# Small maps fetched to 88 partitions and interpolated there, test features scaled on ScalarE and GpSimd

## The chip, the cores and the metric

The kernel runs on one core of a Trainium2 chip. The metric is device time in microseconds (us), the median of several runs. A profiled execution of the same program gives the rows that are shown here; an engine is called by its name in the profile: PE is TensorE (matmuls), DVE is VectorE, ACT is ScalarE, POOL is GpSimd, SP is SyncE, which issues the DMAs.

## The reference

```python
NMEM, NSEQ, C, WF, HF = (30, 16, 256, 22, 22)
WL, HL = (88, 88)
tr = tr / jnp.sqrt(jnp.einsum('bij,bij->bj', tr, tr))[:, None, :]
te = te / jnp.sqrt(jnp.einsum('bij,bij->bj', te, te))[:, None, :]
sim = jnp.einsum('bij,bik->bjk', te, tr)
sim = sim.reshape(nseq, p2, nmem, p2).transpose(2, 0, 1, 3)
labels_down = _bilinear(train_labels, (wf, hf)).reshape(nmem, nseq, p2)
p = jax.nn.softmax(softmax_temp * sim, axis=3)
pmt_down = jnp.einsum('mnij,mnj->mni', p, labels_down).reshape(nmem, nseq, wf, hf)
pmt = _bilinear(pmt_down, (wl, hl))
mean = jnp.mean(pmt, axis=0, keepdims=True)
std = jnp.std(pmt, axis=0, ddof=1, keepdims=True)
certainty = jnp.exp(ALPHA / (1.0 + std ** 2) - ALPHA)
return certainty * mean + test_scores
```

For each of 16 sequences, 30 memory frames give 30 small maps of 22x22 (a softmax of similarities, 484x484 for each frame, times the labels). The maps are enlarged four times in each direction to 88x88, and their mean and spread over the 30 frames give the output.

## The kernel before

There is one loop over pairs of sequences (8 passes). A sequence is 30 slots, one for each memory frame, and six slots make a body, so a sequence has five. The text writes (i, u) for body i and slot u of a sequence, as the code does. In one slot the frame that is being scored goes through this:

- SP fetches a frame 20 slots ahead (raw_all), and, four and two slots ahead, the inverse norms and the labels, spread over the partitions (rkb, labb).
- ACT squares a frame 16 slots ahead (L363), POOL adds its two channel halves (L458), and PE sums them over the channels once in a body, at u = 2 (L714). DVE takes the inverse root in eleven small steps at u = 3 to 5 (L568 to L580).
- POOL scales a frame three slots ahead (L464), ACT rounds one two slots ahead to the float format of the matmuls (L370, hi), and DVE subtracts to get the rest (L585, lo).
- PE computes the scores in four groups of 121 rows, six matmuls each (L730), into six PSUM banks in turn. ACT takes the exponential of a group in place (L382) and DVE multiplies it with the labels and sums (L611). PE may write a bank again once the DVE sum of the group six before has read it.

Each engine works strictly in the order of its program; the hand-written place (i, u) of each step is that order. Around this stream, once in a sequence n, two side chains run.

The first is the small maps. At (0, 1) DVE makes the quotients of the sequence before, takes their mean over the frames off (the mean is kept as a 31st value), and SP writes them to DRAM (quotd) at (0, 2). SP then fetches them again ten times, two DMAs at each of five slots, as five groups of 22 partitions: a map beside itself, and beside its neighbour to the right, below, across and diagonally (tiles one and other, neighbours). POOL multiplies the two (pair_up, L481, at (2, 0)), DVE sums over the frames (sum_up, L640, at (2, 1)), and three matmuls with a constant matrix up turn 22 rows into 88 (lay_lines, L740, right behind the norm matmuls of (2, 2)). ACT copies them out of PSUM (even, L395), and POOL weighs, adds and finishes (L494 to L515).

The second is the test features of the sequence to come. ACT squares them at (1, 0), PE sums them at (1, 2), DVE multiplies them with temperature and inverse norm in four pieces of 242 columns (scale_test, L592), two pieces at the end of (2, 4) and two at the end of (2, 5). ACT rounds the product (round_test, L390) at the end of (3, 0), and POOL takes the rest at (3, 1) (rest_test, L474). PE needs both when the next sequence begins.

A prologue does the same for the first frames before the first score, and an epilogue finishes the last maps after the last one.

## Time and profile before

| what | value |
|---|---|
| median of 3 runs | 2769.64 us (2769.06 to 2769.81) |
| the profiled execution's own time | 2770.78 us |
| its span, first to last instruction | 2769.0 us |
| busy share of the span: PE, DVE, ACT, POOL | 97%, 89%, 76%, 71% |
| chain that ended last: PE L730, DVE L592 | 81%, 2% |

The profile's page gives the busy time of each engine and the chain of work that ended last, followed back from the last instruction. The trace gives the same chain in order of time, the instructions of each engine in a window with what ended the idle time before them, and groups of instructions with their mean duration. Matmuls overlap, so their durations of 0.38 us are not the steps of PE: the starts are.

### The profile page before, as it was taken

The page shows a single profiled execution, that of the slowest core. Times are in us where ns is not written, and L with a number is a line of the kernel's source. Part 1 is how long each engine was busy: PE and PEld are TensorE (multiplying, and loading weights), DVE is VectorE, ACT ScalarE, POOL GpSimd, SP SyncE. Part 2 cuts the span into 40 slices and gives each one's busy share as a digit, 9 for nine tenths or more (in the row PEclk, how much of TensorE's full clock was granted, in tenths as well). Part 3 has the DMA queues.
Part 4 walks back from the last instruction along what each step waited for, and adds up shares of the span by engine and source line. Part 5 has one row for each costly group of instructions (what it writes and reads, how often), then busy time and mean ns, then how long its engine had stood idle before and what let it go on. Part 6 is the DMA issues. An engine that isn't in the chain of part 4 may idle for free.

```text
span 2769.0 us, 59766 instructions
## 1 busy us (share of the span) xinstructions
PE 2684.9 (97%) x15694; PEld 2204.8 (80%) x15694; DVE 2470.3 (89%) x5463; ACT 2104.3 (76%) x4887; POOL 1963.1 (71%) x1216
## 2 busy tenths in 40 slices
PE   3999999999999999999999999999999999999996
PEld 2888888888888888888888888888888888888885
DVE  3998998999989998899989989899899998999896
ACT  4777777777777777777777777777777777777775
POOL 5676766767677676776767667676776767777675
PEclk9999999999999999999999999999999999999998
DMA  6766667676666766677666676766667676776764
GB/s 224 195 187 195 176 181 211 181 196 178 187 184 179 194 183 198 177 202 196 188 190 180 185 203 182 197 178 188 181 180 193 187 196 177 198 201 186 194 178 129
DMA packets 245972, 520.08 MB, mean 188 GB/s; under 512 B 40808, under 2 KB 175696, under 8 KB 245561
## 3 DMA queue, kind: packets, MB, share of 16 engines
q1 hardware_dynamic: 245561, 515.55, 66.9%
q8 instruction: 143, 2.34, 0.4%
q14 instruction: 268, 2.20, 0.3%
HBM read 511.93 MB, written 3.51 MB: 186 GB/s over the span
## 4 chain that ended last, share of the span: by engine, by line
PE 85%; issue 6%; DVE 4%; POOL 2%; DMA 1%; ACT 1%; DVEq 0%; SPq 0%; POOLq 0%; ACTq 0%
PE banks L730 81%; PE banks L714 4%; DVE te_both L592 2%; POOL tsc_all L464 1%; DVE junk L611 1%; ACT hi_all L370 1%; DMA labd<-lab_down 1%; DMA raw_all<-L_conv_train_labels 0%; DVE lo_all L585 0%; PE banks L740 0%; DVE banks L576 0%; DMA rkb<-rkd 0%; DVE num L611 0%; ACT banks L382 0%; DVEq L609 0%
## 5 line engine op out<-in xcount | busy, mean ns | idle before, releaser
L382 ACT ACTIVATE banks<-banks 121x484 f32<-121x484 f32 x1920 | 1078.8, 562 | 577.0 <-PE banks L730 573.4
L730 PE MATMUL banks<-hi_all,te_hi 128*121 128x484 f32 x3840 | 1478.3, 385 | 34.9 <-POOL te_lo L474 22.5
L730 PE MATMUL banks<-lo_all,te_hi 128*121 128x484 f32 x3840 | 1471.5, 383 | 0.0
L611 DVE CUSTOM_DVE_ANT_0 junk<-banks,labb 121x484 bf16<-121x484 f32 x1920 | 1231.0, 654 | 180.1 <-ACT banks L382 142.1
L458 POOL TENSOR_TENSOR sumsq<-sq_all 128x484 f32<-128x484 f32 x496 | 627.3, 1265 | 759.4 <-ACT sq_all L363 736.2
L730 PE MATMUL banks<-hi_all,te_lo 128*121 128x484 f32 x3840 | 1152.1, 381 | 0.0
L464 POOL TENSOR_TENSOR tsc_all<-raw_all,rkb 128x968 f32<-128x968 f32 x483 | 1141.9, 2364 | 10.1 <-DMA rkb<-rkd 10.1
L585 DVE TENSOR_TENSOR lo_all<-tsc_all,hi_all 128x968 fp32r<-128x968 f32 x482 | 861.6, 1788 | 57.7 <-ACT hi_all L370 53.4
L730 PEld LDWEIGHTS banks<-hi_all,te_hi 128*121 128x121 f32 x3840 | 700.6, 182 | 199.4 <-issue 44.7
L730 PEld LDWEIGHTS banks<-hi_all,te_lo 128*121 128x121 f32 x3840 | 700.9, 183 | 144.6
L730 PEld LDWEIGHTS banks<-lo_all,te_hi 128*121 128x121 f32 x3840 | 701.0, 183 | 139.1
L363 ACT ACTIVATE sq_all<-raw_all 128x968 f32<-128x968 f32 x496 | 497.9, 1004 | 8.6 <-DMA raw_all<-L_conv_train_feats 8.6
L370 ACT CAST hi_all<-tsc_all 128x968 fp32r<-128x968 f32 x482 | 478.3, 992 | 0.0
L382 ACT ACTIVATION_READ_ACCUMULATOR banks<-banks 121x1 f32 x1920 | 364.3, 190 | 0.0
L611 DVE DVE_READ_ACCUMULATOR2_ANT num<- 121x1 f32 x1920 | 155.6, 81 | 0.0
L592 DVE SCALAR_TENSOR_TENSOR te_both<-te_both,tempc,te_rkb 128x242 f32<-128x242 f32 x68 | 102.3, 1544 | 16.1 <-DMA te_rkb<-rkd 16.1
L714 PE MATMUL banks<-sumsq,hots 128*32 128x121 f32 x3280 | 101.9, 270 | 0.0
L714 PEld LDWEIGHTS banks<-sumsq,hots 128*32 128x32 f32 x3280 | 88.8, 112 | 0.0
L574 DVE TENSOR_TENSOR banks<-banks,root_r 128x121 f32<-128x121 f32 x246 | 69.8, 284 | 0.2
L576 DVE SCALAR_TENSOR_TENSOR banks<-banks,root_r 128x121 f32<-128x121 f32 x246 | 69.3, 282 | 0.2
L572 DVE TENSOR_SCALAR root_r<-root_r 128x121 int32<-128x121 int32 x82 | 58.7, 716 | 0.1
L714 PE MATMUL banks<-sumsq,first 128*32 128x121 f32 x656 | 34.4, 282 | 25.0 <-POOL sumsq L458 25.0
(52 smaller groups left out, 557.3 us busy)
## 6 DMA issues: line engine op xcount, KB each, us to landing
raw_all<-L_conv_train_feats SPq DMA_DIRECT2D x500, 484.0 KB, 7.5
rkb<-rkd SPq DMA_DIRECT2D x484, 242.0 KB, 7.4
labb<-labd SPq DMA_DIRECT2D x482, 228.8 KB
te_both<-L_conv_test_feat SPq DMA_DIRECT2D x17, 484.0 KB, 8.3
te_both<-L_conv_train_labels SPq DMA_DIRECT2D x32, 226.9 KB, 9.5
te_rkb<-rkd SPq DMA_DIRECT2D x17, 242.0 KB, 8.0
rkd<-rk_rows SPq DMA_DIRECT2D x256, 2.8 KB
one<-quotd SPq DMA_DIRECT2D x68, 58.6 KB
```

The costliest lines, as they stand in the source:

```text
L363: act.activation(sq[s % 2], raw[s % RAW], ACT.Square).then_inc(squared, 1)
L370: act.copy(hi[s % PART], tsc[s % TSC]).then_inc(rounded, 1)
L382: act.activation(bank, bank, ACT.Exp, accum_out=column(den, par, s, t)).then_inc(exped, 1)
L458: pool.tensor_tensor(sumsq[:, s % SUM, :], sq[s % 2][:, 0, :], sq[s % 2][:, 1, :], ALU.add).then_inc(added, 1)
L464: pool.tensor_tensor(tsc[s % TSC], raw[s % RAW], rkb[s % RK][:, :].rearrange("p (o k) -> p o k", o=1).broadcast_to((P, CC, PIX)), ALU.mult ...
L574: dve.tensor_tensor(n_y, n_sum, root_r[:, :], ALU.mult).then_inc(root, 1)
L576: dve.scalar_tensor_tensor(out=n_z, in0=n_y, scalar=-0.5, in1=root_r[:, :], op0=ALU.mult, op1=ALU.mult).then_inc(root, 1)
L585: dve.tensor_tensor(lo[s % PART], tsc[s % TSC], hi[s % PART].bitcast(F32), ALU.subtract).then_inc(rest, 1)
L592: dve.scalar_tensor_tensor(out=te_sc[:, c, at], in0=te_raw[:, c, at], scalar=tempc[:, 0:1], in1=te_rkb[:, at], op0=ALU.mult, op1=ALU.mult) ...
L611: dve.tensor_tensor_reduce(out=junk[t][:, :], in0=s_bank[(s * JT + t) % BANKS], in1=labb[s % LAB][:, :], scale=1.0, scalar=0.0, op0=ALU.mu ...
L714: mm = pe.matmul(n_bank[32 * g:32 * g + 32, 0:JP], (first6 if test is None else first7)[:, :] if r == 0 else hots[:, 31 - r:63 - r], te_ss ...
L730: mm = pe.matmul(s_bank[(s * JT + t) % BANKS], te_part(te, par, c, t), part[s % PART][:, c, :], start=(k == 0), stop=(k == 5))
```

## The change

Three things are changed.

The small maps are no longer combined by matmuls. SP fetches them so that each of 88 partitions, one for each output row, holds the small row above it (above) and the small row below it (below): 4 DMAs instead of 10, at (0, 4), (0, 5) and (1, 1), of which two carry 84 partitions of 682 values. ACT multiplies each tile with its share for that row (share_out, at the ends of (1, 3) and (1, 4)), POOL adds the two (join, (1, 5)), ACT squares the sum (square_up, (2, 0)), POOL multiplies it with its neighbour to the right (pair_up, (2, 1)), and DVE sums both over the frames (sum_up, at the ends of (2, 1) and (2, 2)). POOL's weighing starts one slot earlier, at (2, 3). lay_lines, its wait on PE and even on ACT are gone.

The test features are scaled in two steps off DVE: ACT multiplies the inverse norms with the temperature (heat_test, end of (2, 4), 484 columns), and POOL multiplies the features with them (scale_test, end of (2, 5), 968 columns). The same two steps stand in the prologue.

The constant up (110x264) gives way to share (88x2), and ACT waits for the constants before its first instruction instead of PE.

```diff
-            def neighbours(par, kind):
-
-                whole = quotd[par].rearrange("(y x) m -> y x m", y=WF)
-                at = kind * WF
-                if kind == 4:
-                    sp.dma_start(one[at:at + WF, 0:HF - 1, :], whole[:, 1:HF, :]).then_inc(maps_in, 16)
+            def neighbours(par, k):
+
+                whole = quotd[par].rearrange("(y o x) m -> y o (x m)", y=WF, o=1)
+
+                def many(y0, ys, each):
+                    return whole[y0:y0 + ys].broadcast_to((ys, each, HF * SLOT))
+
+                def lines_of(tile, y0, ys, each):
+                    return tile[y0:y0 + ys * each].rearrange("p x m -> p (x m)")
+
+                if k == 0:
+                    sp.dma_start(lines_of(above, 0, 1, 2), many(0, 1, 2)).then_inc(maps_in, 16)
+                    sp.dma_start(lines_of(above, WL - 2, 1, 2), many(WF - 1, 1, 2)).then_inc(maps_in, 16)
+                elif k == 1:
+                    sp.dma_start(lines_of(above, 2, WF - 1, UPS), many(0, WF - 1, UPS)).then_inc(maps_in, 16)
                 else:
-                    sp.dma_start(one[at:at + WF, :, :], whole).then_inc(maps_in, 16)
-                dx, dy = ((0, 0), (1, 0), (0, 1), (1, 1), (0, 1))[kind]
-                sp.dma_start(other[at:at + WF - dy, 0:HF - dx, :], whole[dy:WF, dx:HF, :]).then_inc(maps_in, 16)
+                    sp.dma_start(lines_of(below, 2, WF - 1, UPS), many(1, WF - 1, UPS)).then_inc(maps_in, 16)
...
                     if i == 0 and u == 4:
                         sp.wait_ge(quot_out, n * ROUND_DONE + 2 * ROUND_DONE)
-                        sp.wait_ge(paired, n + 1)
-                        sp.wait_ge(lined, n + 1)
-                    if i == 0 and u >= 4 or i == 1 and u in (1, 3, 4):
-                        neighbours(par, u - 4 if i == 0 else 2 + (1, 3, 4).index(u))
+                        sp.wait_ge(joined, n + 1)
+                        sp.wait_ge(summed_up, n * 2 + 2)
+                        neighbours(par, 0)
+                    if i == 0 and u == 5:
+                        neighbours(par, 1)
+                    if i == 1 and u == 1:
+                        neighbours(par, 2)
...
             def round_test(n, par):
-                act.wait_ge(te_scaled, n * 2 * CC + 2 * CC)
+                act.wait_ge(te_scaled, n + 1)
                 act.copy(te_hi[:, par * (CC * PIX):(par + 1) * (CC * PIX)], te_sc.rearrange("p c k -> p (c k)")).then_inc(te_rounded, 1)
 
-            def even(n):
-                act.wait_ge(lined, n + 2)
-                act.wait_ge(mixed, n * MIX + MIX)
-                act.copy(lines[:, :, 1:HF + 1], line_bank).then_inc(evened, 1)
+            def share_out(n, k):
+                act.wait_ge(maps_in, n * MAPS_DONE + 2 * MAPS_DONE)
+                act.wait_ge(joined, n + 1)
+                tile = (above, below)[k]
+                act.activation(tile[:, :, :], tile[:, :, :], ACT.Copy, scale=share[:, k:k + 1]).then_inc(shared, 1)
+
+            def square_up(n):
+                act.wait_ge(joined, n + 2)
+                act.wait_ge(summed_up, n * 2 + 2)
+                act.activation(squares, between[:, 1:HF + 1, 0:NMEM], ACT.Square).then_inc(squared_up, 1)
+
+            def heat_test(n):
+                act.wait_ge(te_rkb_in, n * 16 + 16)
+                act.activation(te_rkb[:, :], te_rkb[:, :], ACT.Copy, scale=tempc[:, 0:1]).then_inc(te_heated, 1)
...
+            act.wait_ge(const_in, 48)
             square_test(0)
             for q in range(SQUARE):
                 square(q, q, 1)
+            heat_test(0)
             round_test(0, 0)
             for q in range(ROUND):
...
-                        if i == 2 and u == 3:
-                            even(n)
+                        if i == 1 and u in (3, 4):
+                            share_out(n, u - 3)
+                        if i == 2 and u == 0:
+                            square_up(n)
+                        if i == 2 and u == 4:
+                            heat_test(n + 1)
...
+            def join(n):
+                pool.wait_ge(shared, n * 2 + 4)
+                pool.wait_ge(squared_up, n + 1)
+                pool.wait_ge(mixed, n * MIX + MIX)
+                pool.tensor_tensor(between[:, 1:HF + 1, :], above[:, :, :], below[:, :, :], ALU.add).then_inc(joined, 1)
+
             def pair_up(n):
-
-                pool.wait_ge(maps_in, n * MAPS_DONE + 2 * MAPS_DONE)
-                pool.wait_ge(summed_up, n + 1)
-                pool.tensor_tensor(prods[:, :, :], one[:, :, 0:NMEM], other[:, :, 0:NMEM], ALU.mult).then_inc(paired, 1)
+                pool.wait_ge(joined, n + 2)
+                pool.wait_ge(summed_up, n * 2 + 2)
+                pool.tensor_tensor(prods[:, :, :], between[:, 1:HF, 0:NMEM], between[:, 2:HF + 1, 0:NMEM], ALU.mult).then_inc(paired, 1)
+
+            def scale_test(n):
+                pool.wait_ge(te_heated, n + 1)
+                pool.tensor_tensor(te_sc, te_raw, te_rkb[:, :].rearrange("p (o k) -> p o k", o=1).broadcast_to((P, CC, PIX)),
+                                   ALU.mult).then_inc(te_scaled, 1)
...
+                    if i == 1 and u == 5:
+                        join(n)
+                    if i == 2 and u == 1:
                         pair_up(n)
-                    if i == 2 and u == 4:
+                    if i == 2 and u == 3:
                         weigh(n, 0)
                         weigh(n, 1)
                         weigh(n, 2)
-                    if i == 2 and u == 5:
+                    if i == 2 and u == 4:
                         weigh(n, 3)
                         weigh(n, 4)
                         gather(n, 0)
+                    if i == 2 and u == 5:
+                        scale_test(n + 1)
...
-            def scale_test(n, c, half):
-
-                if c == 0 and half == 0:
-                    dve.wait_ge(te_rkb_in, n * 16 + 16)
-                at = slice(half * (PIX // 2), (half + 1) * (PIX // 2))
-                dve.scalar_tensor_tensor(out=te_sc[:, c, at], in0=te_raw[:, c, at], scalar=tempc[:, 0:1], in1=te_rkb[:, at],
-                                         op0=ALU.mult, op1=ALU.mult).then_inc(te_scaled, 1)
...
-            def sum_up(n):
-                dve.wait_ge(paired, n + 2)
-                dve.wait_ge(lined, n + 1)
-                dve.tensor_reduce(gram[:, :], prods[:, :, :], AX.X, ALU.add).then_inc(summed_up, 1)
+            def sum_up(n, k):
+                dve.wait_ge(*((squared_up, n + 2), (paired, n + 2))[k])
+                dve.wait_ge(mixed, n * MIX + MIX)
+                dve.tensor_reduce(lines[:, k, 1:HF + 1 - k], (squares, prods[:, :, :])[k], AX.X, ALU.add).then_inc(summed_up, 1)
...
-            def lay_lines(n):
-
-                pe.wait_ge(summed_up, n + 2)
-                pe.wait_ge(maps_in, n * MAPS_DONE + 2 * MAPS_DONE)
-                pe.wait_ge(evened, n + 1)
-                for k in range(3):
-                    mm = pe.matmul(line_bank[:, k, :], up[:, k, :], gram[:, :] if k < 2 else one[:, :, NMEM], start=True, stop=True)
-                mm.then_inc(lined, 1)
-
-            pe.sem_inc(lined, 1)
-            pe.wait_ge(const_in, 48)
```

On PE, at the end of (2, 2), behind the norm matmuls, the program before has this:

```order
L714 MATMUL banks<-sumsq,first 32x121 x3
L714 MATMUL banks<-sumsq,hots 32x121 x20
L737 ISA [waits summed_up]
L740 MATMUL banks<-gram,up 88x22 [waits evened,maps_in]
L740 MATMUL banks<-gram,up 88x22
L740 MATMUL banks<-one,up 88x22
L726 REGISTER_ALU
L727 ISA [waits rest]
L730 MATMUL banks<-hi_all,te_hi 121x484 [waits summed]
```

and the changed one this:

```order
L741 MATMUL banks<-sumsq,first 32x121 x3
L741 MATMUL banks<-sumsq,hots 32x121 x20
L753 REGISTER_ALU
L754 ISA [waits rest]
L757 MATMUL banks<-hi_all,te_hi 121x484 [waits summed]
L757 MATMUL banks<-lo_all,te_hi 121x484
```

The three line matmuls and their waits for the DVE sum, the copy and the maps are gone; the scores follow the norm matmuls.

On POOL, from the frame addition of (2, 5) to the first sum of (3, 0), before (terms, both and spreads are the weighing of the maps, sumsq and tsc_all the stream of frames):

```order
L458 TENSOR_TENSOR sumsq<-sq_all 128x484 [waits normed,squared]
L461 ISA
L464 TENSOR_TENSOR tsc_all<-raw_all,rkb 128x968 [waits rest,rkb_in0]
L494 TENSOR_TENSOR terms<-ways,lines 88x92 x2
L499 ISA
L500 TENSOR_TENSOR both<-terms 88x92 [waits mixed]
L455 REGISTER_ALU
L457 REGISTER_ALU [waits squared]
L458 TENSOR_TENSOR sumsq<-sq_all 128x484 [waits normed]
L464 TENSOR_TENSOR tsc_all<-raw_all,rkb 128x968 [waits rest,rkb_in1]
L502 REGISTER_ALU
L503 TENSOR_TENSOR spreads<-both,terms 88x92 [waits mixed]
```

and in the changed program, from the same frame addition on:

```order
L479 TENSOR_TENSOR sumsq<-sq_all 128x484 [waits normed,squared]
L482 ISA
L485 TENSOR_TENSOR tsc_all<-raw_all,rkb 128x968 [waits rest,rkb_in0]
L511 TENSOR_TENSOR te_both<-te_both,te_rkb 128x968 [waits te_heated]
L476 REGISTER_ALU
L478 REGISTER_ALU [waits squared]
L479 TENSOR_TENSOR sumsq<-sq_all 128x484 [waits normed]
L485 TENSOR_TENSOR tsc_all<-raw_all,rkb 128x968 [waits rest,rkb_in1]
L534 REGISTER_ALU
L535 TENSOR_TENSOR spreads<-both,terms 88x92 [waits mixed]
```

A multiply of 968 columns (te_both<-te_both,te_rkb) stands now between the frame scaling of (2, 5) and the frame addition of (3, 0). The three weighing steps that stood there have moved one slot up.

On DVE, the end of (2, 4) and the beginning of the next slot before (L611 is the sum of a score group, ISA its form in this listing):

```order
L580 SCALAR_TENSOR_TENSOR root_r<-banks,root_r 128x121 [waits root]
L590 ISA
L592 SCALAR_TENSOR_TENSOR te_both<-te_both,tempc,te_rkb 128x242 [waits te_rkb_in]
L592 SCALAR_TENSOR_TENSOR te_both<-te_both,tempc,te_rkb 128x242
L670 ISA
L609 REGISTER_ALU [waits labb_in1,summed]
L611 ISA junk,num<-banks,labb 121x484 [waits exped]
L611 ISA num 121x1
L570 REGISTER_ALU
```

and in the changed program:

```order
L609 REGISTER_ALU
L619 SCALAR_TENSOR_TENSOR root_r<-banks,root_r 128x121 [waits root]
L699 ISA
L640 REGISTER_ALU [waits labb_in1,summed]
L642 ISA junk,num<-banks,labb 121x484 [waits exped]
L642 ISA num 121x1
```

The two te_both pieces between the slots are gone; the two at the end of (2, 5) go likewise.

## Rows read from the trace of the kernel before

**Rows 1.** The page: busy us, share of the span and instructions of each engine.

```profile
PE 2684.9 (97%) x15694; PEld 2204.8 (80%) x15694; DVE 2470.3 (89%) x5463; ACT 2104.3 (76%) x4887; POOL 1963.1 (71%) x1216
```

**Rows 2.** The chain in order of time, body starts: start us, us, what.

```profile
1114.29 31.84 PE banks L730 x144
1148.08 9.32 PE banks L730 x42
...
1182.44 31.84 PE banks L730 x144
...
1248.84 31.78 PE banks L730 x144
...
1282.20 31.78 PE banks L730 x144
1315.94 9.31 PE banks L730 x42
1330.99 2.49 DVE te_both L592
...
1350.22 31.78 PE banks L730 x144
1383.38 9.41 PE banks L730 x42
...
1416.94 31.84 PE banks L730 x144
```

**Rows 3.** The timeline of PE: start us, us, instruction, count, idle before, releaser.

```profile
1315.29 0.49 PE L740 MATMUL banks<-gram,up 110*88 110x22 f32 x4
...
1315.78 0.46 PE L730 MATMUL banks<-hi_all,te_hi 128*121 128x484 f32 x1
...
1340.68 0.48 PE L730 MATMUL banks<-hi_all,te_hi 128*121 128x484 f32 x1 [0.50 <-DVE num L611]
```

**Rows 4.** The timeline of ACT, DVE and POOL, same columns.

```profile
1340.08 1.00 ACT L390 CAST te_hi<-te_both 128x968 fp32r<-128x968 f32 x1 [2.14 <-DVE te_both L592]
...
1298.49 1.94 DVE L585 TENSOR_TENSOR lo_all<-tsc_all,hi_all 128x968 fp32r<-128x968 f32 x1 [0.19 <-ACT hi_all L370]
...
1297.11 2.30 POOL L464 TENSOR_TENSOR tsc_all<-raw_all,rkb 128x968 f32<-128x968 f32 x1
...
1304.69 2.55 POOL L481 TENSOR_TENSOR prods<-one,other 110x660 f32<-110x660 f32 x1
```

**Rows 5.** Groups of instructions: form and count, busy us, mean ns, idle before, releaser.

```profile
L382 ACT ACTIVATE banks<-banks 121x484 f32<-121x484 f32 x1920 | 1078.8, 562 | 577.0 <-PE banks L730 573.4 <-issue 2.1
...
L592 DVE SCALAR_TENSOR_TENSOR te_both<-te_both,tempc,te_rkb 128x242 f32<-128x242 f32 x68 | 102.3, 1544 | 16.1 <-DMA te_rkb<-rkd 16.1
...
L640 DVE TENSOR_REDUCE gram<-prods 110x22 f32<-110x660 f32 x17 | 14.1, 830 | 10.1 <-POOL prods L481 10.1
```

**Rows 6.** The line L585 on DVE: duration in ns, least, median, most.

```profile
L585 DVE TENSOR_TENSOR lo_all<-tsc_all,hi_all x482: 1153/1910/3184, 49.7 to 2744.0; 128x968 fp32r<-128x968 f32 x161
```

**Rows 7.** The chain in order of time, the prologue.

```profile
42.95 5.95 POOL tsc_all L464 x3
49.84 3.17 POOL te_lo L474
53.23 18.14 PE banks L730 x72
```

**Rows 8.** The timeline of the epilogue, SP and POOL.

```profile
2752.41 0.28 SPq L262 DMA_DIRECT2D one<-quotd  x1
...
2755.64 0.30 SPq L264 DMA_DIRECT2D other<-quotd  x1
2758.21 1.59 POOL L481 TENSOR_TENSOR prods<-one,other 110x660 f32<-110x660 f32 x1 [13.30 <-DMA other<-quotd]
...
2762.13 1.56 POOL L494 TENSOR_TENSOR terms<-ways,lines 88x92 f32<-88x92 f32 x5 [2.33 <-ACT lines L395]
```

**Rows 9.** The page, DMA issues: tile, count, KB each, median us to landing.

```profile
rkb<-rkd SPq DMA_DIRECT2D x484, 242.0 KB, 7.4
```

91 lines of the change are left out of this document (41 added, 50 removed).

## The prediction

> **What bounds the kernel now.** First the busy shares: PE is busy for 97% of the span [rows 1]. Busy matmul time says little by itself, so the second view is the chain of work in order of time, where the reader is to look at the starts of the bodies, not at the durations [rows 2]. A body without a side chain takes 33.20 us: two of them lie between 1182.44 and 1248.84, and 1350.22 to 1383.38 gives 33.16. The one with the four extra norm matmuls for the test features takes 33.36 (1248.84 to 1282.20). PE is then the bound by itself, and only what is longer than this can be won. Two kinds of body are longer:
>
> - The body that begins behind (1, 2) and ends with the norm and line matmuls of (2, 2): 33.79 (1114.29 to 1148.08) and 33.74 (1282.20 to 1315.94), so 0.59 and 0.54 too long. The timeline of PE shows why: the line matmuls stand from 1315.29 to 1315.78, 0.49 us, and the rest is their start and end [rows 3].
> - The next body, up to (3, 2): 34.36 (1148.08 to 1182.44) and 34.28 (1315.94 to 1350.22), 1.16 and 1.08 too long. The chain leaves PE there for DVE te_both L592, and PE stands before 1340.68 until DVE has summed a group [rows 2, 3]. The four pieces of L592 take 4 x 1544 ns = 6.2 us of DVE in two slots [rows 5]; DVE, busy for 89% [rows 1], can't make that up within the slack of six banks.
>
> The body at the turn of the loop is 33.56 (1383.38 to 1416.94), 0.36 too long, once in two sequences. It isn't touched.
>
> **Part by part, in the loop.** *Line matmuls gone.* PE gets back 0.59 + 0.54 us in each pair of sequences. Nothing takes their place on PE; the scores behind them wait for sums of DVE that are due anyway.
>
> *Test features off DVE.* DVE loses 6.2 us in the stretch where it is late. It gets one more sum over frames, 0.83 us [rows 5], a slot and a half earlier, and the waits below. So both reasons for the stall go, and I take the whole of it: 1.16 + 1.08 us in each pair.
>
> *ACT.* New are two scalings of 682 columns, a square of 660 and a scaling of 484; gone is one small copy. ACT takes 0.56 us for 484 columns [rows 5] and 1.00 for 968 [rows 4], so about 0.75, 0.75, 0.72 and 0.56 us, each at the end of another slot. ACT waits 577.0 us for PE in its 1920 exponentials [rows 5], 1.2 us in each slot, which covers any one of them. The rounding of the test features waited 2.14 us for DVE [rows 4]; now it waits for POOL. It costs 0 either way: even when ACT stood for 3.1 us there, the wait that PE had was for DVE. Were ACT without this slack, 2.8 us a sequence would be 44 us.
>
> *POOL.* The frame scaling of 968 columns takes 2.30 us, so the new multiply of the same form takes 2.3; join, 682 columns, about 1.64, going by the 1.59 us for 660 columns in the epilogue [rows 4, 8]. pair_up shrinks from 660 to 630 columns. The 2.55 us of pair_up in the loop against 1.59 in the epilogue is 0.96 more, which is DVE's subtraction in front of it: POOL and DVE do not run these two forms at once. In the trace L585 begins at 1298.49, inside POOL's scaling from 1297.11 to 1299.41, and ends 1.0 us after that [rows 4]. With this wait for multiply and join, POOL gets about 2.3 + 0.96 + 1.64 + 0.96 = 5.9 us more in a sequence, 94 us in all; its 71% [rows 1] become 75%. The place that matters is (2, 5) to (3, 1): POOL ends its multiply some 3.3 us behind its frame scaling, ahead of ACT, which rounds only at the end of (3, 0), one slot of 33.20 / 6 = 5.5 us later. The weighing was moved a slot up to make this room. I take 0; the cost if it isn't so is the first rival.
>
> *Fetches.* Ten DMAs become four, and SP issues six fewer. The two large ones carry 84 x 682 values, 229 KB each; a spread of 242 KB lands in 7.4 us [rows 9]. The last of them is issued at (1, 1), and ACT asks for it at the end of (1, 3), two slots and more later (11 us at least, and SP runs ahead of ACT). I take 0.
>
> Sum in the loop: (1.13 + 2.24) = 3.37 us in each pair, eight pairs: 27.0 us.
>
> **Prologue.** Before, POOL is through with its first three scalings at 49.84, the rest of the test features takes 3.17 us, and PE begins at 53.23 [rows 7]. Now POOL's multiply comes first (2.3, to 52.1), then ACT's rounding (1.0 and a handover, 53.2), then POOL's rest (2.2 without the wait for DVE, 55.4). The first subtraction of DVE, whose frame is rounded behind the test features now, waits for that and takes 1.0: PE begins at about 56.5, 3.3 us later. ACT's wait for the constants costs nothing if they are there before the first frames are.
>
> **Epilogue.** Ten issues from 2752.41 to 2755.94 become four, over by about 2753.9; POOL began 2.3 us after the end of the last issue [rows 8]. The larger DMAs land between 2.3 us after it and the 7.4 us of a loaded queue [rows 9]. The queue is empty here, so I take 3.5: 0.8 us earlier (bounds 2.0 earlier and 3.1 later). Behind the landing stood 3.92 us to the first weighing (2758.21 to 2762.13) [rows 8]. Now: two scalings on ACT 1.45, join 1.64, pair_up 1.5, sum 0.8, four handovers 0.2, together 5.6. That is 1.7 later; the epilogue is 0.9 later in all.
>
> **Sum.** 2769.0 - 27.0 + 3.3 + 0.9 = 2746.2 us span. The profiled execution took 2770.78, 1.8 more than its span, and the median is 1.1 below it: 2746.8 us. The forecast's own bounds are 2741 (the turn of the loop shrinks too, 2.9; the epilogue's fetch at its low end, 1.2; prologue 1.5 less) and 2757 (epilogue 3.9 more, a third of the stall, 6.0, stays).
>
> **Rival 1: the wait for POOL takes the place of L592 on DVE.** Each subtraction L585 that meets a fresh operation of POOL waits for it: 1.91 us at the median, 3.18 at most [rows 6], 1.27 more. POOL runs behind in the five slots from (2, 3) to (3, 1); if all five are hit, that is 6.4 us, as much as the 6.2 that go, and the stall of 2.24 us in a pair stays: 8 x 2.24 = 17.9, so 2764.7 us. For it: the two are seen to exclude each other [rows 4]. Against it: in nearly every slot the subtraction already begins within a POOL operation and its median already holds 0.8 of the wait; a POOL that is behind moves the moment but doesn't lengthen the operation, and I find room for perhaps 2 us, not 6.
> The Trainium skill ("SBUF — State Buffer", section "Who interferes with whom") has the rule for this: VectorE and GpSimd share a port pair as an exclusive lock, and a VectorE operation with two inputs in SBUF is blocked for the whole of a GpSimd operation that reads SBUF. It speaks against moving elementwise work to GpSimd; by it the time would be this rival's, and the trace agrees that the lock exists, not that it is hit more often.
>
> **Rival 2: the maps arrive late, slower.** ACT's wait for the fetch stands in its queue in front of the exponentials of (1, 4). PE covers what it can with six banks: five groups of 33.20 / 25 = 1.3 us less an exponential and a sum, about 5.2 us. A wait of W costs W - 5.2 in each sequence. With 27.0 - 4.2 = 22.8 us won otherwise, 1.4 in a sequence, it is level at W = 6.6 and slower by more than 0.2% (0.3 in a sequence) from W = 7 on, that is a landing at least 18 us after the issue, against 7.4 us [rows 9]. If the four-fold read of one DRAM row is slow enough to need 20 us, W is 9: 16 x 3.8 = 61, so about 2808 us. Against it: labels and inverse norms are spread the same way, one row to over a hundred partitions, and nobody waits for them in the loop.
>
> **How the numbers follow.** Forecast 0.78, rival 1 0.12, rival 2 0.10. About 0.2% (5.5 us) can be told from no change, which lies from 2764 to 2775. Rival 1 sits on its edge, half to faster and half to the same: faster 0.84, same 0.06, slower 0.10. The forecast's own bounds hold about 0.75, so the range reaches up to rival 1: 2741 to 2764.
>
> **What would show it.** In the chain's body starts, all bodies but those with a test norm or the loop's turn should be 33.2 us, and no piece of the chain should be on DVE at (2, 4) to (3, 1). The rounding of the test features on ACT should have no idle time before it. POOL should be near 75%, DVE near 87%, ACT near 78%. The first score should start at about 56.5 us. Wrong would be: a wait of ACT in front of the first scaling (rival 2), L585 at 3.2 us in several slots of a sequence (rival 1), or a prologue or epilogue longer by more than 5 us.

## The result, and the profile after

The changed kernel takes 2830.15 us (median of 5 runs, 2827.89 to 2831.96), the kernel before, run beside it, 2769.81 us (2769.06 to 2770.57). The ratio is 1.0217, with a 95% interval of 1.0206 to 1.0229: 60 us slower, where 23 us faster was forecast. The profiled execution took 2830.15 us with a span of 2828.2 us.

The page first; it answers to [rows 1].

```profile
span 2828.2 us, 59514 instructions
PE 2700.1 (95%) x15592; PEld 2220.3 (79%) x15592; DVE 2515.7 (89%) x5412; ACT 2147.8 (76%) x4938; POOL 2015.2 (71%) x1250
```

PE has 102 matmuls fewer and is nevertheless busy for 15 us more. DVE lost 6.2 us of work in each sequence, and is busy for 45 us more. So instructions got longer; which ones, the next views tell. The chain in order of time comes next, where the starts of the bodies are to be read, as in [rows 2]:

```profile
1170.58 14.72 PE banks L757 x66
...
1186.92 8.41 DVE lo_all L624
...
1209.18 31.84 PE banks L757 x144
...
1308.95 31.78 PE banks L757 x144
...
1342.11 14.68 PE banks L757 x66
...
1358.40 7.74 DVE lo_all L624
...
1379.98 31.78 PE banks L757 x144
```

The bodies that held the line matmuls are now as short as the others: 1308.95 to 1342.11 is 33.16 us, where it was 33.74. The piece on DVE te_both is gone. But the next body is 37.87 us (1342.11 to 1379.98), in the other sequence of the pair 38.60 (1170.58 to 1209.18): 4.67 and 5.40 too long, where it was 1.08 and 1.16 before. In each of the two the chain leaves PE for one subtraction of DVE, L624 (L585 before). The line itself, as in [rows 6]:

```profile
L624 DVE TENSOR_TENSOR lo_all<-tsc_all,hi_all x482: 1153/1926/8406, 52.6 to 2800.6; 128x968 fp32r<-128x968 f32 x161
...
  PE banks L757: 76.2, 17
```

The median is as before, 1.93 us, and the longest went from 3184 to 8406 ns. PE waits for it 76.2 us, 17 times: once at the beginning of the program (26.0 us) and once in each of the 16 sequences (2.9 us in ten of them, 3.6 us in six). A subtraction of DVE that meets no operation of POOL takes 1.15 us, its bare duration; what a record has above that is read here as waiting, and the record's start as the moment at which DVE asks. The timelines of DVE and POOL around one of them, at (2, 5), show what happens:

```profile
1353.14 1.97 DVE L624 TENSOR_TENSOR lo_all<-tsc_all,hi_all 128x968 fp32r<-128x968 f32 x1 [0.18 <-ACT hi_all L372]
...
1358.40 7.72 DVE L624 TENSOR_TENSOR lo_all<-tsc_all,hi_all 128x968 fp32r<-128x968 f32 x1
```

```profile
1354.04 1.65 POOL L526 TENSOR_TENSOR terms<-ways,between 88x92 f32<-88x92 f32 x2
...
1355.98 1.23 POOL L479 TENSOR_TENSOR sumsq<-sq_all 128x484 f32<-128x484 f32 x1
1357.18 2.29 POOL L485 TENSOR_TENSOR tsc_all<-raw_all,rkb 128x968 f32<-128x968 f32 x1
1359.42 2.30 POOL L511 TENSOR_TENSOR te_both<-te_both,te_rkb 128x968 f32<-128x968 f32 x1
1361.66 1.24 POOL L479 TENSOR_TENSOR sumsq<-sq_all 128x484 f32<-128x484 f32 x1
1362.84 2.26 POOL L485 TENSOR_TENSOR tsc_all<-raw_all,rkb 128x968 f32<-128x968 f32 x1
1365.04 1.32 POOL L535 TENSOR_TENSOR spreads<-both,terms 88x92 f32<-88x92 f32 x1
```

The subtraction of 1353.14 is the usual case: it begins within the frame scaling before this piece, waits for its end at 1354.04, runs in the next microsecond, and POOL's two terms take 1.65 us instead of 0.7 (0.71 in the epilogue), since the first of them waits for DVE. The subtraction of 1358.40 begins within the frame scaling that ends at 1359.47. POOL then runs the new multiply at its bare 2.30 us, an addition and another scaling at their bare durations too, and DVE gets nothing. Only the spreads take 0.95 us more than bare, and DVE ends 1.1 us into them (1366.12). One subtraction has waited for four operations of POOL in a row. Ten of the sixteen are of this kind, 7.7 us. The other six take 8.4 us: there the spreads and means pass as well (0.41 us each), and DVE gets in when POOL goes idle.

PE has by then used up what stood ready. Its timeline when it goes on, and two stretches, while it stands and when it goes on, with the granted clock as the last number but two (busy us of PE, its weight loads, DVE, ACT and POOL before it):

```profile
1366.25 0.76 PE L757 MATMUL banks<-hi_all,te_hi 128*121 128x484 f32 x1 [2.89 <-DVE lo_all L624]
1366.81 0.61 PE L757 MATMUL banks<-lo_all,te_hi 128*121 128x484 f32 x1
1367.21 0.61 PE L757 MATMUL banks<-hi_all,te_hi 128*121 128x484 f32 x1
...
1370.54 0.38 PE L757 MATMUL banks<-hi_all,te_hi 128*121 128x484 f32 x1
```

```profile
1362.00:1366.00 4.00, 1.36 (x7) 0.81 (x5) 4.00 (x1) 3.02 (x6) 4.00 (x3) 1.00 0.00 0
...
1367.00:1368.00 1.00, 1.00 (x4) 0.77 (x3) 0.86 (x3) 0.00 (x0) 0.00 (x0) 0.50 0.04 9
```

PE stood for 2.89 us, and when it went on the granted clock was 0.50, the lower level (1.2 GHz), until about 1369.7. Matmuls start every 0.40 us there instead of every 0.22, so eight of them take 3.4 us instead of 1.8. The stall of 4.67 us is thus 2.9 us of idle time and 1.6 to 1.8 of slow matmuls. This is also why PE's busy time rose.

**Where the 60 us are.** In the loop, a pair of sequences loses 4.67 + 5.40 = 10.07 us, where before it lost 2.24 in the same bodies and 1.13 at the line matmuls: 8 x (10.07 - 3.37) = 53.6 us, if all pairs were like this one. They differ a little, as the stalls do; from the first score to the last, over all pairs, the trace has 54.7 us more. The first score starts at 55.09 (53.23 before): 1.9. The epilogue, from the end of the last frame sum to the end, takes 24.9 us for 22.3: 2.6. Together 2769.0 + 54.7 + 1.9 + 2.6 = 2828.2 us, which is the span.

### The profile page after: what moved, and what is told of

Its sections match the earlier page's. It is cut to its first block, busy times and chain, and to the rows that moved or that the text cites. A ratio compares the mean times of both kernels' runs of the same rounds, so it can differ in the third digit from the quotient of the medians.

```text
span 2828.2 us, 59514 instructions
## 1 busy us (share of the span) xinstructions
PE 2700.1 (95%) x15592; PEld 2220.3 (79%) x15592; DVE 2515.7 (89%) x5412; ACT 2147.8 (76%) x4938; POOL 2015.2 (71%) x1250
## 4 chain that ended last, share of the span: by engine, by line
PE 87%; DVE 5%; issue 3%; POOL 3%; DMA 1%; ACT 1%; SPq 0%; POOLq 0%; ACTq 0%; DVEq 0%
PE banks L757 83%; DVE lo_all L624 4%; PE banks L741 4%; POOL tsc_all L485 2%; ACT hi_all L372 1%; DMA labd<-lab_down 0%; DMA raw_all<-L_conv_train_labels 0%; POOL sumsq L479 0%; DMA rkb<-rkd 0%; POOL terms L526 0%; SPq L213 0%; ACT banks L384 0%; POOL te_both L511 0%; POOL prods L507 0%; POOL between L502 0%
## 5 line engine op out<-in xcount | busy, mean ns | idle before, releaser
L757 PE MATMUL banks<-hi_all,te_hi 128*121 128x484 f32 x3840 | 1490.7, 388 | 76.9 <-DVE lo_all L624 76.2
L485 POOL TENSOR_TENSOR tsc_all<-raw_all,rkb 128x968 f32<-128x968 f32 x483 | 1108.5, 2295 | 11.7 <-DMA rkb<-rkd 11.4
L624 DVE TENSOR_TENSOR lo_all<-tsc_all,hi_all 128x968 fp32r<-128x968 f32 x482 | 1019.2, 2115 | 95.2 <-ACT hi_all L372 90.5
L757 PEld LDWEIGHTS banks<-hi_all,te_hi 128*121 128x121 f32 x3840 | 709.3, 185 | 240.3 <-issue 99.8
L757 PEld LDWEIGHTS banks<-lo_all,te_hi 128*121 128x121 f32 x3840 | 709.0, 185 | 141.6
L502 POOL TENSOR_TENSOR between<-above,below 88x682 f32<-88x682 f32 x17 | 43.2, 2540 | 15.7 <-ACT below L398 15.7
L741 PEld LDWEIGHTS banks<-sumsq,first 128*32 128x32 f32 x656 | 13.1, 109 | 51.6 <-issue 44.6
```

The source lines that it names most:

```text
L485: pool.tensor_tensor(tsc[s % TSC], raw[s % RAW], rkb[s % RK][:, :].rearrange("p (o k) -> p o k", o=1).broadcast_to((P, CC, PIX)), ALU.mult ...
L502: pool.tensor_tensor(between[:, 1:HF + 1, :], above[:, :, :], below[:, :, :], ALU.add).then_inc(joined, 1)
L624: dve.tensor_tensor(lo[s % PART], tsc[s % TSC], hi[s % PART].bitcast(F32), ALU.subtract).then_inc(rest, 1)
L741: mm = pe.matmul(n_bank[32 * g:32 * g + 32, 0:JP], (first6 if test is None else first7)[:, :] if r == 0 else hots[:, 31 - r:63 - r], te_ss ...
L757: mm = pe.matmul(s_bank[(s * JT + t) % BANKS], te_part(te, par, c, t), part[s % PART][:, c, :], start=(k == 0), stop=(k == 5))
```

## The experiments

The theory that these rows suggest is that POOL's new multiply, at (2, 5), is what keeps DVE out. It leaves several things open: which half of the change does it; whether the kind of operation, its length, its place or the moment of DVE's request matters; and what it takes to be rid of it. The short diffs show the main lines of each edit. All edits are against the changed kernel, except for two: the test features alone are moved in the kernel before, and the padded kernel is built on the one with the later weighing.

### One half of the change at a time

The first keeps the small maps of the change, with the test features scaled on DVE as before.

```diff
-                    if i == 2 and u == 5:
-                        scale_test(n + 1)
...
+                        if i == 2 and u >= 4:
+                            scale_test(n + 1, u - 4, 0)
+                            scale_test(n + 1, u - 4, 1)
```

> Only the maps are changed; the test features are scaled by VectorE in four pieces, as before. Common to both theories: in the changed kernel 16 subtractions on VectorE take 7.7 or 8.4 us at (3, 0), behind GpSimd's multiply of the test features. Theory A (that multiply is the cause): none of them here, the old stall of 1.1 us at the scaling on VectorE stays, the line matmuls' 0.57 us a sequence are won, the epilogue is 2.6 us longer: 2769.8 - 9 + 2.6, about 2763 us. Theory B (the maps' own work on GpSimd, join, pairing and the earlier weighing, makes GpSimd late and so VectorE): a stall of several us in each sequence stays, 2800 us or more.

Measured: 2763.94 us, ratio to before 0.9978 (0.9967 to 0.9990). The longest subtraction is 3186 ns, as before. Its chain has the line-matmul body at 33.17 us and the next at 34.40, so the old stall of 1.2 us is still there, as it should be. Fetching the maps to 88 partitions wins 6 us by itself, and no subtraction gets longer.

The second is the kernel before with only the test features moved: the multiply stands at the end of (2, 5), behind the old weighing.

```diff
                         weigh(n, 3)
                         weigh(n, 4)
                         gather(n, 0)
+                        scale_test(n + 1)
```

> Only the test features are changed; the maps are as before, so that in GpSimd's program two weighing steps and a sum stand between the frame scaling of (2, 5) and the new multiply of 968 columns. Theory A1 (VectorE's waiting subtraction is let in behind a frame scaling when another kind of operation follows, but not when the multiply of the same form follows directly): it gets in ahead of the weighing, no subtraction over 3.5 us, the stall of 1.1 us goes (18 us), the prologue is 1.9 us longer: about 2753 us. Theory A2 (the additional 2.3 us of GpSimd in that place keep VectorE out, wherever in the slot they stand): subtractions of 7 us and more in each sequence, 2820 us or more.

Measured: 2875.54 us, ratio 1.0381 (1.0351 to 1.0411), worse than both together. PE waits for DVE's subtraction for 116.1 us, in 17 times, 25.5 of it at the beginning and 5.6 to 5.7 in each sequence. The line, and one subtraction, at (3, 0), with POOL beside it:

```profile
L601 DVE TENSOR_TENSOR lo_all<-tsc_all,hi_all x482: 1153/1923/10562, 53.4 to 2850.5; 128x968 fp32r<-128x968 f32 x161
```

```profile
1037.81 10.45 DVE L601 TENSOR_TENSOR lo_all<-tsc_all,hi_all 128x968 fp32r<-128x968 f32 x1 [0.22 <-ACT hi_all L371]
```

```profile
1037.54 1.25 POOL L467 TENSOR_TENSOR sumsq<-sq_all 128x484 f32<-128x484 f32 x1
1038.73 2.29 POOL L473 TENSOR_TENSOR tsc_all<-raw_all,rkb 128x968 f32<-128x968 f32 x1
...
1045.01 2.23 POOL L483 TENSOR_TENSOR te_lo<-te_both,te_hi 128x968 fp32r<-128x968 f32 x1
```

DVE asks within a frame addition, and seven operations end before it gets in, at 1047.2: this addition, a scaling, the spreads and means, another addition and scaling, and the rest of the test features. The multiply isn't even among them, as it ended ahead of the request. So it needn't be the multiply that keeps DVE out; any operation of POOL can, the scaling of a frame among them, once POOL is late enough. That the harm sits in the moved test features is shown; that the multiply is the operation which is unfair is refuted.

### The form, the order and the length of the multiply

The multiply reads te_rkb through a broadcast. Here it is two plain multiplies of 484 columns.

```diff
-                pool.tensor_tensor(te_sc, te_raw, te_rkb[:, :].rearrange("p (o k) -> p o k", o=1).broadcast_to((P, CC, PIX)),
-                                   ALU.mult).then_inc(te_scaled, 1)
+                for c in range(CC):
+                    pool.tensor_tensor(te_sc[:, c, :], te_raw[:, c, :], te_rkb[:, :], ALU.mult).then_inc(te_scaled, 1)
```

> The changed kernel, with GpSimd's multiply of the test features as two operations of 484 columns without the repeated operand. Theory A1, in the form that the port is kept when an operation of the same form follows: the form is now another, VectorE gets in behind the frame scaling, about 2748 us. Theory A2, in the form that VectorE gets in only where GpSimd's queue has a gap or an operation on fewer partitions: nothing changes, subtractions of 7.7 to 8.4 us, about 2830 us.

Measured: 2832.86 us, ratio 1.0227 (1.0197 to 1.0257), the same as the change. The longest subtraction is 8548 ns. The broadcast isn't the cause, and one more boundary between operations opens no door.

The multiply ahead of the frame scaling of its slot, instead of behind it:

```diff
                     add(q + SQUARE, s + SQUARE, n2 * (TWO // U))
+                    if i == 2 and u == 5:
+                        scale_test(n + 1)
```

> The changed kernel with the multiply of the test features in front of GpSimd's frame scaling of (2, 5) instead of behind it. Both take 2.3 us, so all boundaries on GpSimd stay where they are, and its work too. Theory C (GpSimd's queue: once its next operations are all ready when VectorE asks, VectorE is not let in until GpSimd runs dry): nothing changes, subtractions of about 8 us, 2830 us. Theory D (it is this multiply, its operands, that is not interrupted): the operation at the boundary is now the frame scaling, VectorE gets in, about 2750 us.

Measured: 2827.36 us, ratio 1.0208 (1.0187 to 1.0228). DVE asks within the multiply now, and it is the frame scaling that it isn't let in ahead of:

```profile
1355.90 7.71 DVE L624 TENSOR_TENSOR lo_all<-tsc_all,hi_all 128x968 fp32r<-128x968 f32 x1
```

```profile
1354.68 2.29 POOL L511 TENSOR_TENSOR te_both<-te_both,te_rkb 128x968 f32<-128x968 f32 x1
1356.93 2.26 POOL L485 TENSOR_TENSOR tsc_all<-raw_all,rkb 128x968 f32<-128x968 f32 x1
```

The same 7.7 us (8.4 in two of the sixteen). Which of the two comes first makes no difference.

The multiply on a single column. This kernel leaves the scaling of the test features out and computes other scores, so only its time is of use. So that the numbers stay small, ACT also squares the test features with a factor of 0.01, which the diff does not show.

```diff
-                pool.tensor_tensor(te_sc, te_raw, te_rkb[:, :].rearrange("p (o k) -> p o k", o=1).broadcast_to((P, CC, PIX)),
-                                   ALU.mult).then_inc(te_scaled, 1)
+                pool.tensor_tensor(te_sc[:, 0, 0:1], te_sc[:, 0, 0:1], te_sc[:, 0, 0:1], ALU.mult).then_inc(te_scaled, 1)
```

> The changed kernel with GpSimd's multiply of the test features on one column instead of 968. The test features are left out of the computation by this: the scores are taken from small numbers. Every wait, order and other operation is as in the changed kernel. All theories say that the long subtractions come from these 2.3 us on GpSimd: no subtraction over 3.5 us, the stall of 5 us a sequence gone, about 2745 us (2769.9 - 27 for both stalls of before, + 2.6 epilogue, prologue as before). If stalls stay, the cause is in ScalarE's or VectorE's new steps.

Measured: 2745.04 us, ratio 0.9910 (0.9891 to 0.9930). No subtraction is above 2834 ns, and every body but those with a test norm or the loop's turn is 33.2 us. The instruction, its wait and its place are the same; its 2.3 us of POOL are gone, and with them 85 us, of which 2 lie in the prologue. So the length counts, in this place. The rows of POOL and DVE there show where DVE gets in:

```profile
1317.60 2.28 POOL L485 TENSOR_TENSOR tsc_all<-raw_all,rkb 128x968 f32<-128x968 f32 x1
1319.83 1.12 POOL L511 TENSOR_TENSOR te_both<-te_both 128x1 f32<-128x1 f32 x1
```

```profile
1318.81 2.09 DVE L623 TENSOR_TENSOR lo_all<-tsc_all,hi_all 128x968 fp32r<-128x968 f32 x1
```

DVE asks 1.03 to 1.07 us before the scaling ends, as in the changed kernel, and POOL has by then worked for 13.1 us without a pause, as there too. Yet in all 16 sequences DVE goes on at the end of the scaling, and the single column takes 1.11 to 1.13 us, where it takes 0.19 in the prologue. With the same operations ahead of it and the same moment, DVE is let in before one column and kept out before 968 (or the 484 of the two-part multiply).

### The place: what stands around the multiply

The two terms and the first sum that stood at (2, 4) put between the scaling and the multiply of (2, 5):

```diff
-                    if i == 2 and u == 4:
+                    if i == 2 and u == 5:
                         weigh(n, 3)
                         weigh(n, 4)
                         gather(n, 0)
-                    if i == 2 and u == 5:
                         scale_test(n + 1)
```

> The changed kernel, with the last two weighing steps and the first sum moved back from (2, 4) to (2, 5), in front of the multiply of the test features. Theory A1: as in the run with the test features alone, VectorE gets in ahead of the weighing, the subtraction takes about 1.9 us, the stall goes, about 2748 us. Theory A2: GpSimd's work from (2, 5) to (3, 0) is 1.3 us more than in the changed kernel, VectorE waits for all of it or until the 88-partition operations of (3, 0), 2830 us or more.

Measured: 2873.35 us, ratio 1.0373 (1.0343 to 1.0403). The subtraction of (2, 5) is let in after all (1204.69, 1.92 us), and the one behind it, at (3, 0), is kept out for 10.5 us, just as in the kernel with the test features alone. The two runs have POOL's work in the same order there, and lose nearly the same.

The opposite: the whole weighing behind the multiply, from (3, 3) on, and what waits for it later too.

```diff
-                    if i == 2 and u == 3:
+                    if i == 3 and u == 3:
                         weigh(n, 0)
...
-                    if i == 2 and u == 4:
+                    if i == 3 and u == 4:
                         weigh(n, 3)
...
-                    if i == 3 and u == 0:
+                    if i == 3 and u == 5:
                         gather(n, 1)
```

> The changed kernel with the weighing, inversion and finishing of the maps half a sequence body later: weighing at (3, 3) to (3, 5), inversion at (4, 1), certainty at (4, 2), end at (4, 3). The multiply of the test features stays at (2, 5), but GpSimd is idle for some 2 us in the slots before it and has nothing but the frames behind it in (3, 0). Theory C: GpSimd runs dry after the multiply or one frame later; VectorE may be kept out of one boundary, for 4 to 5 us, but not for 8; PE loses 0 to 1 us a sequence, 2747 to 2765 us. Theory D: the multiply keeps VectorE out and the frame addition and scaling behind it too: a stall of 2 us or more in each sequence, 2780 us or more.

Measured: 2747.14 us (2746.95 to 2747.95), ratio 0.9918 (0.9901 to 0.9934). It beats both kernels, and all of the change is in it. The line, then POOL and DVE around the multiply:

```profile
L624 DVE TENSOR_TENSOR lo_all<-tsc_all,hi_all x482: 1153/1926/3301, 53.3 to 2718.3; 128x968 fp32r<-128x968 f32 x161
```

```profile
1319.41 1.23 POOL L479 TENSOR_TENSOR sumsq<-sq_all 128x484 f32<-128x484 f32 x1 [1.81 <-ACT sq_all L365]
1320.60 2.29 POOL L485 TENSOR_TENSOR tsc_all<-raw_all,rkb 128x968 f32<-128x968 f32 x1
1322.84 3.22 POOL L511 TENSOR_TENSOR te_both<-te_both,te_rkb 128x968 f32<-128x968 f32 x1
```

```profile
1321.98 1.94 DVE L624 TENSOR_TENSOR lo_all<-tsc_all,hi_all 128x968 fp32r<-128x968 f32 x1 [0.20 <-ACT hi_all L372]
```

POOL has been idle for 1.81 us ahead of (2, 5). DVE asks within the scaling, is let in at its end, and now it is the multiply that waits: 3.22 us instead of 2.30. The order of the three operations is the same as in the changed kernel, and so is the moment within the scaling to 0.2 us. What POOL had to do before them isn't, nor is what follows them.

Two runs divide that. First, only the second half of the weighing is moved, and its first three terms stay at (2, 3):

```diff
-                    if i == 2 and u == 4:
+                    if i == 3 and u == 2:
                         weigh(n, 3)
                         weigh(n, 4)
                         gather(n, 0)
-                    if i == 3 and u == 0:
+                    if i == 3 and u == 3:
                         gather(n, 1)
```

> The changed kernel, in which of the weighing only the second half is put behind the test features: two terms and the first sum from (2, 4) to (3, 2), the spreads and means from (3, 0) to (3, 3), and the steps that wait for them a slot or two later. The first three terms of the weighing stay at (2, 3), ahead of the multiply. Theory C (GpSimd has too much in the stretch from (2, 3) to (3, 1), and a subtraction that it once keeps out stays out until it goes idle): GpSimd goes idle before the frame addition of (2, 5), no subtraction above 3.5 us, all bodies 33.2 us, about 2747 us. The rival (the three terms of (2, 3) are enough to put GpSimd behind): the 7.7 us subtractions of (2, 5) stay, and about 2820 us or more.

Second, only the spreads and means, which stand behind the multiply, are moved:

```diff
-                    if i == 3 and u == 0:
+                    if i == 3 and u == 3:
                         gather(n, 1)
                         gather(n, 2)
```

> The changed kernel, in which only what stands behind the multiply is moved: spreads and means from (3, 0) to (3, 3), and the steps that wait for them one slot later. All that stands ahead of the multiply stays. If what GpSimd has behind the multiply decides: it goes idle 2.2 us sooner in (3, 0), right behind the frame scaling, so the subtraction of (2, 5) takes 7.7 us less at least 1, no more than 6.7 us, or none is kept out, and the time falls to between 2747 and 2815 us. If what stands ahead decides: the subtraction of (2, 5) is still kept out by the multiply, the addition and the scaling, which now no spreads follows: it is let in when GpSimd goes idle, at the same 7.4 to 7.7 us, and the time stays within 2820 to 2832 us.

Measured: 2751.98 us, ratio 0.9934 (0.9917 to 0.9950), for the first; 2828.82 us, ratio 1.0215 (1.0198 to 1.0232), for the second, whose 16 long subtractions still take 7.7 us. POOL in the first:

```profile
1320.71 1.23 POOL L479 TENSOR_TENSOR sumsq<-sq_all 128x484 f32<-128x484 f32 x1 [1.75 <-ACT sq_all L365]
...
1324.15 3.21 POOL L511 TENSOR_TENSOR te_both<-te_both,te_rkb 128x968 f32<-128x968 f32 x1
```

To move the spreads and means alone, from behind the multiply, cures nothing. To move the two terms and the sum that stood ahead of it at (2, 4) as well cures all 16: POOL is idle for 1.75 us before the slot of the multiply, and DVE is let in. So the work ahead of the multiply counts. It doesn't decide alone: with the single column DVE is let in although all of that work is in its place, and in the run with the two terms and the sum put between, POOL is idle for 1.75 us before (2, 5) as well, and DVE is kept out one slot later, 7.9 us after that pause. A kernel in which only the work ahead is moved was not run. (The second has six subtractions of 8.4 us fewer, which the spreads and means had made out of 7.7.)

### The moment of the request

In the changed kernel DVE asks 1.03 to 1.07 us before the scaling ends, in the one with the later weighing 0.88 to 0.92. That could be the difference. The first attempt put the request behind one root step in the program:

```diff
-                            if t == 2:
+                            if t == 2 and (i, u) != (2, 5):
                                 take_rest(q + ROUND, s + ROUND)
                             if u >= 3 and (u - 3) * JT + t < RSQ:
                                 inverse_root(n2 * (TWO // U) + (s // U + 2), (u - 3) * JT + t)
+                            if t == 2 and (i, u) == (2, 5):
+                                take_rest(q + ROUND, s + ROUND)
```

> The changed kernel with one step of the inverse root (0.2 us on VectorE) in front of the subtraction of (2, 5) instead of behind it, so that VectorE asks 0.2 to 0.3 us later: 0.8 us before the end of GpSimd's frame scaling instead of 1.05. Theory E (the moment of asking decides; in the traces it was let in at back-to-back boundaries with 0.2 to 1.0 us left, and kept out with 0.96 to 1.07): let in, about 2750 us, if the next subtraction is let in too. Theory C: nothing changes, 2830 us.

Measured: 2830.18 us, ratio 1.0218 (1.0197 to 1.0238). The request stayed at 1.03 to 1.07 us before the end: ACT's rounding sets it, and the small step filled a gap. It says nothing for or against.

The second attempt waits for the rounding first and does the root step then:

```diff
+                                if (i, u) == (2, 5):
+                                    dve.wait_ge(rounded, q + ROUND + 1)
+                                    inverse_root(n2 * (TWO // U) + (s // U + 2), (u - 3) * JT + t)
                                 take_rest(q + ROUND, s + ROUND)
```

> The changed kernel with VectorE's step of the inverse root between the wait for the rounded frame of (2, 5) and the subtraction, so that VectorE asks for the port 0.3 us later than its operands are there: about 0.75 us before the end of GpSimd's frame scaling instead of 1.05. (In the run with the step merely in front, the moment did not move, since the rounding on ScalarE set it.) GpSimd's program and backlog are unchanged. Theory E (the moment of asking decides: at boundaries between two operations with nothing between them VectorE was let in with up to 0.95 us left, and kept out with 0.96 to 1.08): let in behind the frame scaling, the subtraction takes about 1.8 us, the stall of 5 us goes, about 2750 us, if the one of (3, 0) is let in too. Theory C (GpSimd's backlog decides): kept out as before, 7.7 us and more, 2830 us.

Measured: 2825.40 us, ratio 1.0201 (1.0172 to 1.0231). DVE asks with 0.65 to 0.69 us left, and its subtraction takes 7.33 us (8.02 in six of the sixteen). From the other side: the kernel with the later weighing, with a small operation of POOL (0.26 us) ahead of the scaling of (2, 5), so that more of the scaling is left when DVE asks:

```diff
                     add(q + SQUARE, s + SQUARE, n2 * (TWO // U))
+                    if i == 2 and u == 5:
+                        pool.wait_ge(pad_ready, n + 1)
+                        pool.tensor_tensor(pad[:, :], pad[:, :], pad[:, :], ALU.mult).then_inc(pad_ready, 1)
```

> The kernel with the weighing later (2747.1 us, no VectorE operation kept out; VectorE asked 0.88 to 0.92 us before the end of the frame scaling of (2, 5)), with one small GpSimd operation of 128x48 in front of that frame scaling, which moves its end and the multiply behind it by about 0.2 us. GpSimd still idles in the slots before and has no backlog. Theory E: VectorE now asks some 1.1 us before the end, is kept out at the multiply, and then until GpSimd is idle, 5 to 6 us: stalls of 1 to 3 us a sequence, 2765 to 2800 us. Theory C: let in, nothing changes but 0.2 us of GpSimd, 2747 us.

Measured: 2755.29 us, ratio 0.9947 (0.9924 to 0.9970). DVE asks with 1.10 to 1.14 us left, and all 16 subtractions at the multiply are let in. So 0.67 us is kept out, 0.9 is let in, 1.05 is kept out and 1.12 is let in: in neither kernel does moving the moment change whether DVE is let in. The 8 us that this run is slower than the one without the small operation lie in three sequences, whose bodies together are 8.4 us longer; there the subtraction of (3, 1) is kept out once:

```profile
167.97 8.32 DVE L629 TENSOR_TENSOR lo_all<-tsc_all,hi_all 128x968 fp32r<-128x968 f32 x1 [0.22 <-ACT hi_all L373]
```

In the other thirteen the same request at the same place is let in. A POOL that has 0.26 us more to do is already at the edge.

Last, whether POOL's program matters at the boundary: two more wait instructions, both long fulfilled, ahead of the multiply.

```diff
+                pool.wait_ge(te_squared, n + 1)
+                pool.wait_ge(te_rkb_in, n * 16 + 16)
                 pool.wait_ge(te_heated, n + 1)
```

> The changed kernel with two more waits, both long fulfilled, ahead of GpSimd's multiply of the test features, so that one wait instruction stands between the frame scaling and it. At boundaries with such instructions between (join, pairing, first sum) VectorE was let in with up to 1.10 us left. Theory F (the gap that they make is what lets VectorE in): let in, about 2750 us. Theory C, and E if one instruction makes no difference: 2830 us.

Measured: 2824.59 us, ratio 1.0198 (1.0169 to 1.0228). DVE is kept out for 7.72 us as before. A fulfilled wait between two operations of POOL lets nobody in.

## Why the prediction was wrong

**The step that failed** is the one on POOL: that POOL "ends its multiply some 3.3 us behind its frame scaling, ahead of ACT", that the weighing moved a slot up makes the room, and "I take 0". It asked only whether POOL is in time with its own results. It was: the multiply ended 2.25 us behind the frame scaling, ACT's rounding of the test features has no wait in the loop, and POOL's share is 71%. The weighing moved a slot up, to (2, 3) and (2, 4), didn't make the room: it fills the slot before the multiply, and moving half of it away with the spreads and means brings the kernel to 2752 us. What the new work cost is not POOL's time but DVE's, in a subtraction that has nothing to do with the test features.

**Rival 1 named the mechanism and bounded it wrongly.** It said that the wait for POOL takes L592's place on DVE, at 1.27 us for each subtraction, since 3.18 us was the longest of the trace before, and that "a POOL that is behind moves the moment but doesn't lengthen the operation". This takes for granted that DVE is let in at the end of the operation that it met. In the kernel before it always was: of 482 subtractions none is above 3184 ns. In the changed one it isn't, 16 times; the price is 5.8 to 6.5 us above the median, at one place. The bound was read off a trace that hadn't been in the state in question. By the Trainium skill ("SBUF — State Buffer", section "Who interferes with whom") the pair of ports is held for one whole instruction, and issue order decides who blocks. The runs agree on the lock and not on the order: after the instruction that held it, up to six more of GpSimd went ahead of a VectorE that had been waiting since before they started (10.5 us).

**The rest of the price** wasn't in any case: an idle PE of 2.9 us is followed by eight matmuls at half clock, 1.6 to 1.8 us more. Of the 7.7 us of the subtraction, what stood ready in PE's six banks hid 4.8.

**Terms that held.** *Line matmuls*, 1.13 us in each pair, 9.0 in all: the body is 33.16, and in the kernel with the maps alone the sixteen bodies from one norm to the next are 7.9 us shorter. That kernel wins 6 us and not 8 since its epilogue is longer. *The stall of L592*, 2.24 in each pair: with the long waits gone it is gone whole. The chain of the kernel with the later weighing, where the body from (2, 2) to (3, 2), 1305.69 to 1338.85, is 33.16 us, and the next, to 1372.01, too:

```profile
1305.69 31.78 PE banks L757 x144
...
1338.85 31.78 PE banks L757 x144
...
1372.01 9.41 PE banks L757 x42
```

*ACT*: 0.855 us for each scaling of 682 columns (0.75 forecast), 0.746 for the square (0.72), 0.689 for 484 columns (0.56), and no wait of PE for any of it. *Fetches*: in the loop nobody waits for them, so rival 2 did not happen:

```profile
L398 ACT ACTIVATE above<-above,share 88x682 f32<-88x682 f32 x17 | 14.5, 855 | 14.3 <-DMA below<-quotd 14.3
L511 POOL TENSOR_TENSOR te_both<-te_both,te_rkb 128x968 f32<-128x968 f32 x17 | 38.7, 2279 | 0.0
L392 ACT CAST te_hi<-te_both 128x968 fp32r<-128x968 f32 x17 | 16.8, 987 | 8.8 <-POOL te_both L511 8.8
```

The 14.3 us are the one wait of the epilogue, and the 8.8 that of the prologue. The second row shows in passing that not one of the 17 multiplies had to wait for DVE: 2279 ns is bare.

**Terms that were mis-sized.** *Prologue*, +3.3 forecast and +1.9 measured. The chain there:

```profile
41.85 6.58 POOL tsc_all L485 x3
48.43 2.19 POOL te_both L511
...
52.57 2.40 DVE lo_all L624
...
55.09 5.10 PE banks L757 x14
```

POOL's scalings began 1.1 us earlier than in [rows 7], and everything behind them came 1.4 to 1.5 us earlier than forecast, in the order that was forecast. *Epilogue*, +0.9 forecast and +2.6 measured. SP's timeline and ACT's first scaling:

```profile
2808.85 0.66 SPq L258 DMA_DIRECT2D above<-quotd  x1
...
2811.01 0.75 SPq L263 DMA_DIRECT2D below<-quotd  x1
```

```profile
2815.51 0.86 ACT L398 ACTIVATE above<-above,share 88x682 f32<-88x682 f32 x1 [14.32 <-DMA below<-quotd]
...
2821.34 0.95 POOL L526 TENSOR_TENSOR terms<-ways,lines 88x92 f32<-88x92 f32 x3 [0.92 <-DVE lines L671]
```

The four issues took 0.56 to 0.82 us each, where those before took 0.28 to 0.35. They were over 2.9 us after the first began, not 1.5. The landing took 3.75 us (3.5 forecast), and from there to the first weighing 5.83 (5.6 forecast). So the issues hold most of the miss.

*Shares*, which were forecast at 75% for POOL, 87% for DVE and 78% for ACT, are 75%, 89% and 78% in the kernel with the later weighing. DVE's subtractions last 1938 ns there in the mean, against 1788 before, 72 us over all 482 of them. That much of rival 1 is true even in the fast kernel: DVE waits for POOL more often. But these waits are of one operation each, spread over the sequence, and no body got longer by them.

**The sum without the failed step.** The kernel with the later weighing does all that the change does and lands at 2747.1 us, against the forecast of 2746.8. That it is so near is in part luck: its loop is 28.3 us shorter (27.0 forecast), its first score 2.6 us later (3.3) and its epilogue 2.9 us longer (0.9), so the errors, of up to 2 us, cancel. The time of the change itself was missed by 83 us through one bound.

**What stays open.** What decides at a boundary between two POOL operations whether a waiting DVE gets in. These did not decide it in the places where they were varied: the broadcast in the multiply, whether the multiply or the frame scaling comes first, a fulfilled wait between, and the time for which DVE had been asking. Two things did: the length of the next operation (one column for 968), and half of the weighing moved out of the slot ahead, together with the spreads and means. No run shows why either does. At every wait of 7.3 to 10.5 us, POOL had been without a pause for 7.8 to 13.5 us when DVE asked. But that isn't the rule either: with the single column it was 13.1 us and DVE was let in, and in the padded kernel POOL works without a pause from 1323.15 to 1345.34, and lets four subtractions in on the way (2.16, 1.25, 2.60 and 1.68 us).

## What to carry to other kernels

A longest wait that a trace shows is a bound only for the occupancy that the trace had. When elementwise work goes from VectorE to GpSimd, look for the stretch in which GpSimd loses its last pause, and for a two-input VectorE instruction on the critical path there; as the upper bound, price it at all of GpSimd's operations up to its next pause, not at one. GpSimd's mean share says nothing on this: it was 71% in the slow kernel and 75% in the fast one with the later weighing. In the kernel of 2752 us, what made the difference was a few short operations moved to a later slot, which take 1.8 us together when nothing is in their way. Here it helped to move work with a late deadline (the weighing, whose result no engine needs soon) behind that stretch; moving it by one slot, to stand closer to the multiply or further ahead of it, did not.
